# Storing one block of columns as 120 rows and 8 rows in one tile of every four

**Trace summary.** The page is one execution under the profiler, slowest core; times in us unless marked ns, Lnnn a source line. Parts: engine busy times, 40 slices in busy tenths (PEclk is TensorE's granted clock), DMA queues, the critical chain, the costliest instruction groups (busy, mean ns, idle before and its releaser), DMA issues.

```text
span 770.5 us, 10608 instructions
## 1 busy us (share of the span) xinstructions
PE 650.6 (84%) x3392; PEld 364.7 (47%) x3392; DVE 668.0 (87%) x1120; ACT 52.4 (7%) x65; POOL 0.7 (0%) x6
## 2 busy tenths in 40 slices
PE   5999999998988888998889888889898898889920
PEld 3545555454654444644456544445444565444510
DVE  3999999999988888998889888889798898889930
ACT  1000000000000000000000000000000000000000
POOL 0000000000000000000000000000000000000000
PEclk9999999999999999899999999999899999999975
DMA  9979999999999999999999999999999999999991
GB/s 371 424 326 439 436 414 434 413 443 424 432 423 448 423 424 432 432 421 434 430 430 413 440 426 427 436 416 432 435 430 433 427 427 402 435 438 414 418 433 48
DMA packets 13115, 319.44 MB, mean 415 GB/s; under 512 B 1456, under 2 KB 1456, under 8 KB 1968
## 3 DMA queue, kind: packets, MB, share of 16 engines
q1 hardware_dynamic: 10656, 294.13, 89.5%
q10 hardware_dynamic: 2448, 25.17, 7.7%
HBM read 29.88 MB, written 289.41 MB: 414 GB/s over the span
## 4 chain that ended last, share of the span: by engine, by line
DMA 54%; PE 17%; DVE 15%; issue 9%; DVEq 1%; SPq 0%; ACT 0%
DMA out_dram<-out_sb 53%; DVE out_sb L280 12%; PE slot L209 8%; PE slot L213 7%; DVE out_sb L265 3%; PE slot L201 2%; DMA x_sb<-x_dram 1%; DVEq L261 1%; DVEq L268 0%; DVEq L135 0%; SPq L155 0%; ACT xt_sb L168 0%; DVEq L260 0%; DVEq L255 0%; DVEq L92 0%
## 5 line engine op out<-in xcount | busy, mean ns | idle before, releaser
L209 PE MATMUL slot<-w_sb,xt_sb 64*128 64x448 f32 (+6 forms) x1536 | 597.2, 522 | 79.5 <-DVE out_sb L280 72.2
L280 DVE TENSOR_TENSOR out_sb<-slot,x_sb 128x768 f32<-128x768 f32 (+6 forms) x736 | 639.6, 911 | 1.6 <-PE slot L213 1.5
L213 PE MATMUL slot<-w_sb,xt_sb 64*128 64x384 f32 (+6 forms) x1472 | 563.1, 514 | 0.0
L209 PEld LDWEIGHTS slot<-w_sb,xt_sb 64*128 64x128 f32 x1536 | 266.2, 191 | 272.9 <-DVE out_sb L280 256.5
L213 PEld LDWEIGHTS slot<-w_sb,xt_sb 64*128 64x128 f32 x1472 | 246.6, 191 | 39.8 <-issue 17.0
L265 DVE TENSOR_TENSOR out_sb<-slot,x_sb 128x64 f32<-128x64 f32 x384 | 80.0, 214 | 70.1 <-DMA out_dram<-out_sb 54.6
L168 ACT COPY xt_sb<-slot 128x768 f32<-128x768 f32 x64 | 51.1, 799 | 666.7 <-PE slot L201 666.7
L201 PEld LDWEIGHTS slot<-identity,x_sb 128*128 128x128 f32 x384 | 44.2, 149 | 60.3 <-DVE out_sb L280 45.9
L201 PE MATMUL slot<-identity,x_sb 128*128 128x128 f32 x384 | 59.7, 295 | 7.8 <-DMA x_sb<-x_dram 7.6
L168 ACT ACT_TABLE_LOAD x1 | 1.3, 1283 | 2.2 <-issue 2.2
L192 POOL TENSOR_SCALAR_AFFINE_SELECT identity<-identity 128x128 f32<-128x128 f32 x1 | 0.3, 293 | 0.2 <-POOL identity L190 0.2
## 6 DMA issues: line engine op xcount, KB each, us to landing
out_dram<-out_sb SPq DMA_DIRECT2D x30, 4896.0 KB, 34.8
out_dram<-out_sb SPq DMA_DIRECT2D x30, 3936.0 KB, 35.4
x_sb<-x_dram ACTq DMA_DIRECT2D x15, 1536.0 KB, 19.4
out_dram<-out_sb SPq DMA_DIRECT2D x2, 2912.0 KB, 20.1
out_dram<-out_sb SPq DMA_DIRECT2D x2, 1984.0 KB, 14.9
out_dram<-out_sb SPq DMA_DIRECT2D x2, 1440.0 KB, 12.9
out_dram<-out_sb SPq DMA_DIRECT2D x2, 1312.0 KB, 12.6
out_dram<-out_sb SPq DMA_DIRECT2D x2, 1184.0 KB, 20.2
```

What stands on the lines that cost most here:

```text
L209: nc.tensor.matmul(slots[slot][:, 0, 0:even * E], xt_sb[0:E, k, :], w_sb[0:E, q * E:(q + even) * E], start=True, stop=True).then_inc(even_ ...
L213: nc.tensor.matmul(slots[slot][:, 1, 0:jn * E], xt_sb[E:2 * E, k, :], w_sb[E:2 * E, q * E:(q + jn) * E], start=True, stop=True).then_inc(o ...
L280: done = nc.vector.tensor_tensor(both, products, xj.to_broadcast([P, 2, jn * E]), ALU.mult)
```

**Timings so far.**

| | before |
|---|---|
| time, median of 3 runs (lowest to highest) | 771.73 us (771.34 to 772.2) |
| the profiled execution: time, span | 772.3 us, 770.5 us |
| busy: TensorE matmul, VectorE, ScalarE | 650.6 us, 668.0 us, 52.4 us |
| bytes moved by DMA, mean rate | 319.44 MB, 415 GB/s |
| HBM read, written | 29.88 MB, 289.41 MB |
| chain of waits that ended last | DMA 54%, PE 17%, DVE 15%, issue 9% |
| last VectorE instruction ends | 739.7 us |
| packets of the queue that stores and loads the weights | 10656, for 74 transfers of 128 rows |

**Reference program.**

```python
xi = x[:, i_idx, :]
xj = x[:, j_idx, :]
y = jnp.einsum('bpe,pef->bpf', xi, W) * xj
```

**Patch.** The store of the first chunk of each tile with `s == 3` (7 tiles in all: once in each round) is split. Field pairs 0 and 1 go as one transfer of 128 rows; field pair 2 (37 pairs, 9,472 bytes a row) goes as a transfer of rows 0 to 119 and one of rows 120 to 127. The counts that VectorE and the end of the program wait for are raised to match. The computation is the same.

```diff
+    SIDE_TILE = 3
+    SIDE = (2, 3)
+    SIDE_ROWS = [(0, P - 8), (P - 8, P)]
+
+    def extra_stores(c, s, chunk):
+
+        if s % 2 == 0:
+            return len(FINE[chunk]) - 1
+        if chunk:
+            return 0
+        return len(SIDE_ROWS) * (c + (1 if s > SIDE_TILE else 0))
...
-                    for k0, k1 in FINE[n] if s == 0 or left == 0 else [chunk]:
+                    ranges = FINE[n] if s == 0 or left == 0 else [chunk]
+                    side = s == SIDE_TILE and left and n == 0
+                    if side:
+                        ranges = [(chunk[0], SIDE[0])]
+                    for k0, k1 in ranges:
                         sp.wait_ge(scaled, tile * UNITS + end_of(k1))
                         cols = pair_cols(k0, k1)
                         sp.dma_start(out_tiles[2 * c + s // 2, s % 2, :, cols],
                                      out_sb[s % 2][:, cols]).then_inc(stored[s % 2][n], 16)
+                    if side:
+                        sp.wait_ge(scaled, tile * UNITS + end_of(SIDE[1]))
+                        cols = pair_cols(*SIDE)
+                        for p0, p1 in SIDE_ROWS:
+                            sp.dma_start(out_tiles[2 * c + s // 2, s % 2, p0:p1, cols],
+                                         out_sb[s % 2][p0:p1, cols]).then_inc(stored[s % 2][n], 16)
...
-                    sp.wait_ge(stored[b][n], 16 * (TILES // 2 + len(FINE[n]) - 1))
+                    rounds = (TILES - 2) // ROUND
+                    side = len(SIDE_ROWS) * rounds if b == SIDE_TILE % 2 and n == 0 else 0
+                    sp.wait_ge(stored[b][n], 16 * (TILES // 2 + len(FINE[n]) - 1 + side))
...
-                        extra = len(FINE[chunk]) - 1 if s % 2 == 0 else 0
-                        dve.wait_ge(stored[s % 2][chunk], (c * 2 + s // 2 + extra) * 16)
+                        dve.wait_ge(stored[s % 2][chunk], (c * 2 + s // 2 + extra_stores(c, s, chunk)) * 16)
```

**Estimate beforehand.** Stores bound the steady part, one lagging engine the end. Relieved of 19.6 us, it ends near 750 us; fifteen ending at 753 to 755 plus 2.5, with 1.2 above span, gave 757.5 us; 8 in 10 between 753 and 764.

**After the run.** Change in run time: +2.8%.

The changed kernel takes 793.59 us (median of 6 runs, 789.63 to 797.4), the kernel before 771.97 us (6 runs beside it). The ratio is 1.0278, with a 95% interval of 1.0261 to 1.0294: slower by 21.6 us. The profiled execution has a span of 791.2 us, 20.7 us longer than before.

The account below looks back on a forecast made before the run.

Parts of the forecast that it names:

- What bounds the kernel: Steady part: stores bind, 16 DMA engines busy 1.00 at 428 GB/s; at the end one engine works alone some 16 us.
- How the transfers are dealt out: Split stores: 120 rows give fifteen engines 8 each and the last none; the 8 single rows go to 8 others.
- If the lagging engine is the last one: End of run: the engine given no 120-row work is the lagging one, ending near 750 us instead of 770.
- The relief of 2.8 us a tile: Third field pair's store in seven split tiles: the last engine is spared 2.8 us each, 19.6 us in all.
- way to the other side: End of run: the lagging engine takes single rows, keeps its lag and gains 2.5 us, 774.2 us; slower had chance 0.08.
- the 2.5 us of added bytes: Single rows of seven split tiles: each of 8 engines gains an eighth of 19.6 us, 2.5 us.
- The price of a packet: Split stores: 74 KB per engine costed at 27 GB/s, 2.8 us; 14 more transfers' sequencer time hidden by full queues.
- From span to time: Whole run: the run's time is 1.2 us above the profiled span.

**Why the prediction was wrong.**

The forecast was 757.5 us, 14 us faster; the kernel became 21.6 us slower (793.59 against 771.97 us).

- **What bounds the kernel.** The forecast had the stores as the bound and one lagging engine's tail as the end. Right: the DMA share is 1.00 from 135 to 705 us before and after, and in the kernel before the last engine landed its last store 16.4 us behind the median engine.
- **How the transfers are dealt out.** 120 rows on 15 engines and 8 rows on 8 engines, as forecast, as far as counts can show it: the store queue has 161 = 7 x (15 + 8) packets more besides those of the rows.
- **"If the lagging engine is the last one."** The forecast took the engine that gets none of the 120 rows for the one that lags. This step failed. With the 120 rows stored alone (rows 120 to 127 left out), the engine that got none of them stood among the others at the first split tile, at 98.7 us. A slow engine, whose packets there took 832 to 882 ns in place of 818, came at 100.0 us and took its share like the rest. The relief of 2.8 us a tile (eight rows of 9,472 bytes) went to an engine that had no need of it: it was 1.9 us ahead of the next at the second split tile and 6.4 us at the third. The forecast had this case as its way to the other side, but priced it at 774.2 us, from the 2.5 us of added bytes alone.
- **The price of a packet.** This is the step that made the outcome. The forecast costed every byte at the rate of an undisturbed engine, 27 GB/s, however the rows are split, and so had no term for the split itself. In the split tiles the 9,472-byte packets took 530 ns in the mean and not 356, and packets of other sizes around them were stretched too. Together that is 19.3 us more for each engine than before, and the rate in the steady part fell from 428 to 414 GB/s.
- **From span to time.** A small term: the forecast added 1.2 us. The profiled execution of the kernel before has 772.3 us for a span of 770.5, so 1.8 us; the 1.2 is that span against the median of other runs. The sum comes out 0.6 us low by it, which changes nothing in the outcome.

**The main cause:** storing a block of 128 rows as ranges of fewer rows makes its DMA packets, and others that move beside them, longer, and the stores bound this kernel: split into 120 and 8 rows, the 9,472-byte packets took 530 ns in place of 356, and the rate fell from 428 to 414 GB/s. With the same columns stored as one separate transfer of 128 rows the kernel took 772.4 us, no change; as two transfers of 64 rows, with equal work for each engine, 785.8 us; with the 120 rows alone, 783.4 us. So the loss is not the price of shorter packets or of a further transfer, and it comes without uneven work. More transfers did not cost more: four of 32 rows gave 784.8 us and eight of 16 rows 781.9 us.

What lies beneath it is argued, and borne out in part: with fewer rows in a transfer, engines come to move neighbouring rows at the same moment, and slow each other. By the Trainium skill, "DMA: Bandwidth & Descriptors", section "The descriptor swizzle", an engine of a 128-partition transfer serves rows that all lie on one of SBUF's 16 ports: two groups of four rows, 32 apart. By the Trainium skill, "SBUF — State Buffer", section "Door 1: The DMA port swizzle", neighbouring rows share a port by fours, and 32 or 64 neighbouring rows reach the same 8 ports. The first describes transfers into SBUF. From these two I infer, for stores, that 16 engines in a 64-row transfer meet by twos, and that 8 engines in 8 rows meet by fours. The traces agree in these: 64 and 32 rows gave the same mean packet in the first split tile (599 and 591 ns), 16 rows a longer one (793 ns), and the 8 rows by themselves the longest (2240 ns). The last is more than four times 356 ns, so sharing by fours doesn't account for all of it. No record names the row or the port of a packet. And the runs don't tell reading in SBUF from writing in DRAM: neighbouring rows in SBUF lie close together in the output too (every second example), so that crowding at the DRAM end is a rival that no run here rules out.

Two things stay open. The 8 rows alone cost 1.9 us, by an estimate that subtracts the bytes left out; behind the 120 rows they add 793.6 - 783.4 = 10.2 us, of which 1.2 us are their bytes. The records show four engines far behind the others at the end of the changed kernel, and I didn't find out which. And one engine of the kernel before falls behind by about 1.4 us every 46 us. Its packets take some 4% longer than undisturbed ones, one after the other (22 of them 30.5 us in place of 29.3); why they do was not tried.

**What to carry to other kernels.**

Before rows are split off a transfer to relieve a DMA engine, find in the packet records that the engine to be relieved is the one that lags, and try the same cut by columns, with all 128 rows, beside it. A busy share of 1.00 says only that packets are under way; when stores bound a kernel, compare GB/s over the same stretch, and the duration of packets of one size. Where only a stretch of columns must go by itself, a transfer of all 128 rows cost nothing here (772.4 against 772.4 us).

**What the runs showed of the hardware that was not expected.**

- Six 9,472-byte packets from eight neighbouring rows, started within 32 ns on different engines, took 1606 to 2904 ns, and 356 ns undisturbed.
- The harm reaches beyond the split packets: with 128 rows as 64 and 64, the 39,168-byte packets, which are full 128-row stores, had a mean of 1485 ns against 1459 ns before.
- Splits that disturb each tile can make the tail shorter: with eight transfers of 16 rows the last engine was 7.7 us behind the median at the end, against 16.4 us before. The median engine ended 18.5 us later all the same.
